# Two graph networks on one core: inputs turned on the host, and a new order of work in the first network

**Profiler page.** The page is one execution under the profiler, slowest core; times in us unless marked ns, Lnnn a source line. Parts: engine busy times, 40 slices in busy tenths (PEclk is TensorE's granted clock), DMA queues, the critical chain, the costliest instruction groups (busy, mean ns, idle before and its releaser), DMA issues. The chain is left out here.

```text
span 1861.9 us, 32065 instructions
## 1 busy us (share of the span) xinstructions
PE 1764.2 (95%) x10312; PEld 1662.8 (89%) x10312; DVE 1425.2 (77%) x3275; ACT 640.9 (34%) x1406; POOL 785.8 (42%) x866
## 2 busy tenths in 40 slices
PE   7999999999999999999789999999999999999994
PEld 6889989898898888889689999999999989999994
DVE  4676666757667676676758988989889898888987
ACT  3233233233332333343333333333333243342332
POOL 2244233233333342343235455545455455454543
PEclk9999999999999999999989999999999999999997
DMA  6011010100101001010120110101001010110100
GB/s 195 1 38 37 17 57 0 54 20 17 57 0 54 20 27 47 0 56 16 62 83 1 38 37 17 57 0 54 20 21 53 0 54 20 37 37 17 54 1 34
DMA packets 58400, 65.72 MB, mean 35 GB/s; under 512 B 18880, under 2 KB 58304, under 8 KB 58304
## 3 DMA queue, kind: packets, MB, share of 16 engines
q1 hardware_dynamic: 58304, 64.76, 11.1%
HBM read 39.58 MB, written 25.17 MB: 35 GB/s over the span
## 5 line engine op out<-in xcount | busy, mean ns | idle before, releaser
L981 PE MATMUL core_bank<-core_w,n_ht 128*128 128x384 f32 x3456 | 625.6, 337 | 16.1 <-DVE n_hs L1246 16.1
L981 PEld LDWEIGHTS core_bank<-core_w,n_ht 128*128 128x128 f32 x3456 | 597.2, 188 | 21.2 <-DVE n_hs L1246 21.2
L307 PE MATMUL core_bank<-n_ht,core_w 128*128 128x512 f32 x1728 | 404.8, 391 | 0.7 <-DVE n_ht L640 0.7
L307 PEld LDWEIGHTS core_bank<-n_ht,core_w 128*128 128x128 f32 x1728 | 324.6, 189 | 66.9 <-DVE n_ht L640 1.1
L1131 POOL TENSOR_TENSOR n_hl<-n_hb,n_hl 128x384 fp32r<-128x384 f32 x256 | 251.9, 1005 | 168.6 <-ACT n_hl L1059 166.1
L1059 ACT ACTIVATE n_hl<-n_hb 128x384 fp32r<-128x384 f32 x256 | 126.9, 523 | 440.4 <-DVE n_hb L1246 440.4
L647 DVE TENSOR_TENSOR n_n<-core_bank,n_n 128x512 fp32r<-128x512 f32 x192 | 128.0, 687 | 150.8 <-ACT n_n L413 133.3
L530 POOL TENSOR_TENSOR n_hl<-n_hb,n_hl 128x384 fp32r<-128x384 f32 x128 | 120.4, 941 | 246.7 <-ACT n_hl L429 218.5
L328 PE MATMUL core_bank<-core_w,n_ht 128*128 128x384 f32 x1152 | 217.3, 337 | 0.0
L413 ACT ACTIVATE n_n<-core_bank 128x512 fp32r<-128x512 f32 x192 | 112.9, 595 | 262.3 <-PE core_bank L307 262.3
L328 PEld LDWEIGHTS core_bank<-core_w,n_ht 128*128 128x128 f32 x1152 | 199.4, 188 | 2.5
(11 more groups left out here) (127 smaller groups left out, 2292.8 us busy)
## 6 DMA issues: line engine op xcount, KB each, us to landing
core_x<-in_x SPq DMA_DIRECT2D x16, 768.0 KB, 4.5
x<-core_o SPq DMA_DIRECT2D x16, 768.0 KB, 3.8
core_x<-x SPq DMA_DIRECT2D x16, 768.0 KB, 4.5
out<-core_o SPq DMA_DIRECT2D x16, 768.0 KB, 3.7
core_a<-in_adj SPq DMA_DIRECT2D x64, 64.0 KB, 3.5
n_raw<-in_L_gnn_W_lin SPq DMA_DIRECT2D x2, 576.0 KB, 7.4
n_raw<-in_L_gnn_Wl SPq DMA_DIRECT2D x2, 576.0 KB, 10.0
n_raw<-in_L_gnn_Wr SPq DMA_DIRECT2D x2, 576.0 KB, 6.8
```

What stands on the lines that cost most here:

```text
L307: last = pe.matmul(ps[:, :], lhsT=W[l][side][a][:, k, c * P:(c + 1) * P], rhs=HT[g][b][:, k, :], start=(k == 0 and j == 0), stop=(k == KC ...
L981: last = pe.matmul(ps[:, 0:D], lhsT=HT[g][:, a, c, t * P:(t + 1) * P], rhs=W[l][m][b][:, c, :], start=(c == 0 and j == 0), stop=(c == KC - ...
```

**Old kernel.**

| | before |
|---|---|
| time, median of 3 | 1863.62 us (1862.41 to 1863.7) |
| the profiled execution: its own time, its span | 1863.61 us, 1861.9 us |
| TensorE matmuls busy | 1764.2 us, 95% of the span |
| VectorE busy | 1425.2 us, 77% |
| ScalarE busy | 640.9 us, 34% |
| GpSimd busy | 785.8 us, 42% |
| first matmul of the first and of the second network's work | 8.67 us, 936.55 us |
| granted TensorE clock, mean | 0.983 |
| chain that ended last | TensorE 30%, issue 9%, VectorE 5% of the span |

**Task.**

```python
def _L0_gnn_ref(...):                       # first network
    for l in range(L):
        m_left = jnp.einsum('bsh,oh->bso', h, W_left[l])
        m_right = jnp.einsum('bsh,oh->bso', h, W_right[l])
        u_left = jnp.einsum('bih,bjh->bij', h, m_left) / temper
        u_right = jnp.einsum('bih,bjh->bij', h, m_right) / temper
        u = u_left * adj_tri + u_left * diag_mask + u_right * jnp.swapaxes(adj_tri, 1, 2)
        delta_exp_u = jnp.exp(u) * adj
        attention = delta_exp_u / (jnp.sum(delta_exp_u, axis=2, keepdims=True) + 1e-10)
        h_lin = jnp.einsum('bsh,oh->bso', h, W_lin[l]) + b_lin[l]
        h = jax.nn.relu(_layer_norm(jnp.matmul(attention, h_lin), ln_a[l], ln_b[l]))
    return h
...                                         # second network, each layer:
                u = jnp.einsum('bid,bjd->bij', h, h) / temper
                a = jax.nn.softmax(u, axis=-1)
                delta = a * adjacency_matrix
                attn = delta / (jnp.sum(delta, axis=-1, keepdims=True) + 1e-10)
                ctx = (attn * upper) @ hl + diag_a[..., None] * hs + (attn * lower) @ hr
                # hl, hs, hr = h @ wl.T + b_l, h @ ws.T + b_s, h @ wr.T + b_r
                h = jax.nn.relu(layer norm of ctx)
...
x = _layernorm(x + _L0_gnn_ref(x, adj, ...), axis=-1)
x = _layernorm(x + _L1_gnn_ref(x, adj, ...), axis=-1)
```

**Change tried.** The host now also hands over x turned (`x_t`), adjacency turned (`adj_t`) and four kinds of weights turned. In the first network the TensorE transposes of x, adjacency and weights are gone: x_t is loaded in three pieces into one buffer `F` and split from there. C of the last instance moves into the next step, between its N2 and N3, as for all other instances. The scores come behind two linear projections where they came behind one. The orders of VectorE, ScalarE, GpSimd and the DMA queue change with that. In the second network only the adjacency transposes and VectorE's copy of them are gone, and weights are split from their loads.

```diff
             def body(it, ...):                                  # TensorE
                     for i in range(KC):
                         project_scores(it, l, g, i)
-                    if k:
-                        combine(it, *divmod(k - 1, PAIR))
+                    if not none_before:
+                        combine(it if k else it - 1, *divmod((k - 1) % INST, PAIR))
                     for i in range(KC, 2 * KC):
                         project_scores(it, l, g, i)
                     project(it, l, g, 0)
+                    project(it, l, g, 1)
                     scores(it, l, g)
-                    project(it, l, g, 1)
                     project(it, l, g, 2)
-                    if k < INST - 1:
+                    if nl:
                         head(it, nl, ng)
-                        project(it, l, g, 3)
-                    else:
-                        project(it, l, g, 3)
-                        ...
-                            head(it + 1, nl, ng)
-                        combine(it, l, g)
+                    project(it, l, g, 3)
...
             def split_x(it, g, c):                              # ScalarE, new
+                if not (isinstance(it, int) and it == 0):
+                    act.wait_ge(bank_full, jobs.done(("H", LAYERS - 1, g, GT - 1), it - 1))
+                act.wait_ge(xt_in[c], (it * PAIR + g + 1) * 16)
+                act.activation(HT[g][0][:, c, :], F[:, c, :], ACT.Copy).then_inc(ht_hi, 1)
...
                     split_n(it, l, g)                           # ScalarE body
                     split_h(it, l, g, 0)
+                    split_h(it, l, g, 1)
+                    if not nl and not (k and last):
+                        for c in range(KC):
+                            split_x(it + (k == INST - 1), ng, c)
                     exps(it, l, g)
-                    split_h(it, l, g, 1)
                     split_h(it, l, g, 2)
...
                     if k == 0:                                  # GpSimd body
                         masks(it, 1)
-                    split_h(it, l, g, 3)
                     if k == INST - 1:
                         final_deviation(it, 0)
                         if not last:
                             masks(it + 1, 0)
-                        deviation(it, l, g)
+                    split_h(it, l, g, 3)
...
             def split_x(it, g, c):                              # VectorE, new
+                dve.wait_ge(ht_hi, (it * INST + g) * KC + (c + 1))
+                dve.tensor_tensor(HT[g][1][:, c, :], F[:, c, :], as_f32(HT[g][0][:, c, :]), ALU.subtract).then_inc(xt_lo, 1)
...
-                    split_n(it, l, g, 0)                        # VectorE body
-                    if k == 0 and not first:
-                        ended = finish(it, it - 1, LAYERS - 1, 1)
-                    for i in range(1, KC):
-                        split_n(it, l, g, i)
-                    if k:
-                        statistics(it, *divmod(k - 1, PAIR))
+                    for i in range(KC):
+                        split_n(it, l, g, i, ...)
+                    if not none_before:
+                        statistics(it, *before)
                     for i in range(KC, 2 * KC):
                         split_n(it, l, g, i)
-                    if k:
-                        ended = finish(it, it, *divmod(k - 1, PAIR))
-                    if k < INST - 1:
-                        add_bias(it, l, g, 0)
-                    if ended and k == 0:
-                        final_statistics(it, it - 1, 1, ended)
+                    if not none_before:
+                        ended = finish(it, *before)
+                    add_bias(it, l, g, 0)
+                    add_bias(it, l, g, 1)
+                    if not nl and not (k and last):
+                        for c in range(KC):
+                            split_x(it + (k == INST - 1), ng, c)
+                    if ended:
+                        final_statistics(it, before[0], before[2], ended)
                     mask_scores(it, l, g)
...
                     add_bias(it, l, g, 2)
...
-                    if ended and k:
-                        final_statistics(it, it, 0, ended)
...
+                    if nl:
+                        split_t(it, nl, ng)
+                    if ended:
+                        minus_mean(before[0], before[2])
+                    add_bias(it, l, g, 3, ...)
...
+    laid = {..., "x_t": rows.transpose(0, 3, 2, 1),              # host
+            "adj_t": np.asarray(inputs["adj"]).transpose(0, 2, 1)}
```

More of the change, by code:

```diff
@@ L32, with __init__ @@
 class Plan:
-    def __init__(self, body, last, head, skip_at=0):
+    def __init__(self, body, last, head, skips):
         self.jobs, self.body, self.last = len(body), body, last
-        self.ahead = body.index(head[0])
+        self.ahead = body.index(head[0]) if head else len(body)
         self.behind = len(body) - self.ahead - len(head)
         assert body[self.ahead:self.ahead + len(head)] == head
[L45 to L48, removed]
+        assert len(skips) == -len(body) % RING
+        skips = [body.index(name) for name in skips]
+        self.bank_of = {name: (p + sum(p >= s for s in skips)) % RING for p, name in enumerate(body)}
         self.need = {}
@@ L230, in store @@
                 sp.dma_start(og[step * PAIR + g], O[g][:, :, :]).then_inc(stored[g], 16)
-            for m in range(HEAD_MATS):
-                weight(m)
-            sp.wait_ge(made, MADE)
-            load(0, 0, first=True)
-            for m in range(HEAD_MATS, len(mats)):
-                weight(m)
+            for k in range(KC):
+                load_x_t(0, 0, k)
+                weight(0, k)
+            for m in range(1, HEAD_MATS):
+                for k in range(KC):
+                    weight(m, k)
+            sp.wait_ge(made, MADE)
+            blocks(A[0], ag[0], a_in[0])
+            blocks(AT[0], atg[0], a_in[0])
+            for c in range(KC):
+                sp.wait_ge(xt_lo, c + 1)
+                load_x_t(0, 1, c)
             for l in range(LAYERS):
@@ L240, in _ @@
                     sp.dma_start(dst[:, l], src[l].partition_broadcast(P)).then_inc(c_in, 16)
-            load(0, 1, first=True)
+            for m in range(HEAD_MATS, len(mats)):
+                for k in range(KC):
+                    weight(m, k)
+            blocks(A[1], ag[1], a_in[1])
+            blocks(AT[1], atg[1], a_in[1])
+            for g in range(PAIR):
+                load_x(0, g)
             for i in range(len(raw)):
-                sp.wait_ge(w_lo, i + 1)
+                sp.wait_ge(w_lo, (i + 1) * KC)
@@ L244, in _, with step @@
                 next_weight(i)
-            with sp.Fori(0, STEPS - 1, 1) as it:
-                for g in range(PAIR):
-                    load(it + 1, g)
-                    store(it, g)
+            def step(it):
+                sp.wait_ge(a_free[0], it + 1)
+                blocks(A[0], ag[(it + 1) * PAIR], a_in[0])
+                for c in range(KC):
+                    sp.wait_ge(xt_lo, (it * PAIR + 1) * KC + c + 1)
+                    load_x_t(it + 1, 0, c)
+                sp.wait_ge(a_free[1], it + 1)
+                blocks(A[1], ag[(it + 1) * PAIR + 1], a_in[1])
+                sp.wait_ge(p_done, it * (2 * INST) + 2 * INST)
+                blocks(AT[0], atg[(it + 1) * PAIR], a_in[0])
+                sp.wait_ge(x_free[0], it + 1)
+                load_x(it + 1, 0)
+                for c in range(KC):
+                    sp.wait_ge(xt_lo, (it * PAIR + 2) * KC + c + 1)
+                    load_x_t(it + 1, 1, c)
+                store(it, 0)
+                sp.wait_ge(p_done, it * (2 * INST) + 2 * INST + 2)
+                blocks(AT[1], atg[(it + 1) * PAIR + 1], a_in[1])
+                sp.wait_ge(x_free[1], it + 1)
+                load_x(it + 1, 1)
+                store(it, 1)
@@ L249, in _ @@
+            with sp.Fori(0, STEPS - 1, 1) as it:
+                step(it)
+            sp.wait_ge(a_free[0], STEPS)
+            blocks(A[0], atg[0], core.next_a_in)
+            for i in range(len(raw), len(core.next_mats)):
+                sp.wait_ge(core.next_w_lo, i - len(raw) + 1)
+                next_weight(i)
             sp.wait_ge(x_free[0], STEPS)
-            sp.wait_ge(a_free[0], STEPS)
             sp.wait_ge(stored[0], 2 * 16)
             sp.dma_start(X[0][:, :, :], og[0]).then_inc(core.next_x_in, 16)
-            for q in range(2):
-                sp.dma_start(A[0][q * NODES:(q + 1) * NODES, :, q * NODES:(q + 1) * NODES], ag[0][q]).then_inc(core.next_a_in, 16)
@@ L264, in _ @@
             pe.wait_ge(made, MADE)
[L265 to L272, removed]
             pe.wait_ge(bank_full, jobs.ahead)
@@ L280, in head, with weight_ready, project_scores @@
             def head(it, l, g):
-                if l == 0:
-                    pe.wait_ge(a_in[g], (it + 1) * 32)
-                    ps = start(("A", l, g, 0), it - (g == 0))
```

(144 more changed lines are left out.)

215 lines of the change are left out of this document (83 added, 132 removed).

**Predicted.** The prediction took TensorE to bound the first network: 1864 - 74 us of gains + 102 us of waits and slow matmuls at 14 boundaries = 1892, taken as 1888 us for some overlap, 8 times in 10 within 1840 to 1915.

**Effect.** Change in run time: +3.2%.

| | before | after |
|---|---|---|
| time, median | 1863.12 us (1862.41 to 1863.7, 4 runs) | 1923.11 us (1921.78 to 1926.07, 4 runs) |
| ratio to before | | 1.0322, 95% interval 1.031 to 1.0334 |
| profiled execution: its time, its span | 1863.61 us, 1861.9 us | 1926.07 us, 1924.3 us |
| first matmul of the second network | 936.55 us | 1000.41 us |
| granted TensorE clock, mean | 0.983 | 0.951 |

The account below looks back on a forecast made before the run.

Parts of the forecast that it names:

- TensorE bounds the first network: First network: its matmuls follow almost without a gap, so what leaves TensorE's queue or makes it wait moves the end.
- a chain through VectorE, GpSimd and ScalarE: Group ends: work ahead of masked scores delays ScalarE's first score copy, so the fourth combine waits 5.9 us at 14 boundaries.
- the price of slow matmuls at a boundary: At each of 14 boundaries: 1.4 us for matmuls slower after a wait, beside the 5.9 us wait; 102 us together.
- The waits and slow matmuls that would go: First network: score waits and slow scores covered by a second projection, 23 us; small waits before the step-ending combine, 7 us.
- The transposes: First network's loop: turning adjacency and x leaves TensorE, 1.66 us per group, all but the first of 16 groups; 25 us gained.
- The start: First projection: starts at about 6 us instead of 19.25, with x and first weights arriving turned, in pieces; 13 us gained.
- The change of networks and the second network: Between the networks and in the second, where VectorE and the load of x wait next: perhaps 6 us gained.
- overlap that did not show: Whole kernel: some overlap will remain, so the forecast took 1888 us instead of the summed 1892.

**Why the prediction was right in its direction and wrong in size.**

The main cause of the measured outcome, a time up from 1863.1 to 1923.1 us: in the two instances of each step in which a group of graphs has just been finished, VectorE's fixed order puts the split of x and the final statistics ahead of the masked scores. In the step shown these start 13.0 us after the first linear projection, where they started 5.9 us after it before. ScalarE then normalises ahead of its first score copy, and the last of the four combines in the next instance waits for that copy's bank. Each of 14 such boundaries costs 9.2 us, 129 in all. With the masked scores put first (with them the third bias, and ScalarE's exponentials ahead of its copies of x) the kernel took 1858.4 us; with only the normalisation moved behind the score copies, 1888.0 us; with both, 1828.0 us, which is 35 us below the kernel before. So the orders of VectorE and ScalarE cost at least 95 us (the last of these kernels still waits 21 us for the split of x), and the rest of the change, taken together, is a gain; no run parts the dropped transposes from the carried combine.

The prediction was 1888 us (1840 to 1915), slower. The direction was right, and by the mechanism that the forecast named, so not by luck; the measured 1923 lies above the range. Point by point:

- That TensorE bounds the first network, and that a chain through VectorE, GpSimd and ScalarE would make the fourth combine wait at 14 boundaries: right, shown by the three runs above. The forecast had the bank free 24.3 us after the first linear projection; it came free at 24.8 at the end of a step (134.16 against 109.32) and at 25.4 at the next boundary (169.17 against 143.74).
- The step that failed most is the price of slow matmuls at a boundary. The forecast was 7.3 us for each boundary: the fourth combine 5.9 us late, and 1.4 us for matmuls that run slower behind the wait; 102 us in all. The boundary shown measured 9.4 us, and the mean of the 14 is 9.2, 129 in all: the fourth combine is 6.6 to 7.2 us late, 6.9 in the mean, and it and the three projections behind it take 1.7 to 3.0 us longer than undisturbed ones, 2.3 in the mean. Parted another way, TensorE stands for 5.3 us at a boundary (74.6 us of waits in all), less than the 5.9 forecast, and its matmuls run slow for 3.9 us, where the forecast had 1.4. The forecast took the 1.4 from a single wait, behind which the scores ran 6.03 us in place of 4.58. Here TensorE stands three times in a row, for probabilities, for a bias's bank and for the projection's bank, with 3 and 6 matmuls between; the granted clock is 0.67 over this stretch and 0.73 over the three projections behind it. Over the 14 boundaries the slow matmuls took 55 us where the forecast had 20, and the waits 75 where it had 83: 27 us of the miss.
- The waits and slow matmuls that would go, 30 us: right by the trace. Between the second instance and the last linear projection the kernel before waited 23 us, and its scores ran 8 us longer behind five of these waits. But this stretch, 862.6 us, held 41 us more than 31 undisturbed instances of the changed kernel (25.1 us each, and 1.23 more in the 16 with transposes of h: 798 us) and 14 times 1.66 us of transposes of x and adjacency. Some 6 of the 10 us left over are in the place of the scores: an undisturbed instance with transposes of h took 26.5 us before (154.93 to 181.45) and takes 26.3 after (190.24 to 216.58). The rest stays open. The forecast had no term for these; its 30 us against the 41 are 11 us, which count in the other direction.
- The transposes, 1.66 us in each of 15 groups, 25 us: borne out. The step at full clock with both orders mended takes 103.8 us without its two waits of 1.5 us; the undisturbed step before takes 104.2 us without its waits of 1.1 us and its two transposes of 1.66.
- The start, 13 us: wrong by its second half. TensorE did start its projections at 5.62 in place of 19.25, but of the 13.6 us only 5.3 us were left at the second instance, and 1.7 of them are one group's transposes, which the forecast counts among its 15; so 3.6 were gained in place of 13. Only the loads of the first projection were looked at, not what drains its banks: VectorE waited for the constants first. With that wait moved to the first bias the kernel took 1915.4 us, 7.7 us less.
- The change of networks and the second network, 6 us of gain: it came out as 2.8 us of loss. The second network gained 1.5 us; its adjacency transposes are gone (0.43 us of TensorE in each of 16 groups), but TensorE's wait for the load of x in this network grew from 6.0 to 11.9 us: it reaches each load sooner, and the load doesn't come sooner. Between the networks 4.3 us were lost. There VectorE, with the last combine nearly there, takes a split of the next weights first and waits 4.04 us for ScalarE's copy, which stands behind the normalisation; no run tested this part.

```profile
978.62 1.36 DVE L598 TENSOR_TENSOR core_w<-n_raw,core_w 128x1152 fp32r<-128x1152 f32 x1 [4.04 <-ACT core_w L405]
```

Together: 27 - 11 + 9 + 9, and 4 us taken off for overlap that did not show, make 38 us. That is the distance between the forecast loss of 24 us and the 62.4 us between the two profiled executions; between the medians the miss is 35 us.

**What to carry to other kernels.**

When work moves from the bounding engine to the others, price the latency of the longest chain through their fixed orders, not their load: VectorE was 74% busy, and the loss came from what it did first. Follow such a chain to every bank and buffer that the bounding engine needs next; the last one that it reaches sets how late the engine comes. Where the chain makes TensorE stand several times in a row, the slow matmuls are a price of their own, which one taken from behind a single wait can miss: here 3.9 us in place of 1.4. An operation that nobody needs soon (statistics, a normalisation, a wait for constants) belongs behind the first one that the bounding engine's next bank hangs on, but the split that feeds its next operand has a deadline too: put last, it cost 21 us here.

**What the runs showed of the hardware.**

Short waits of TensorE did not all cost the same. Three in a row, 1.58, 1.54 and 1.86 us with 3 and 6 matmuls between them, came with a granted clock of 0.67 over 8.4 us and 0.73 over the next 8.5 us, where three projections took 8.48 us in place of 6.30. One of 1.74 us, with the masked scores first, left the clock at 1.00 and the projections at 6.30.

The split of x on VectorE, with both inputs in SBUF, doesn't have one price. The view of the tile in the kernel after (min, median, max in ns):

```profile
L603 DVE TENSOR_TENSOR n_ht<-n_f,n_ht x48: 677/693/1357, 4.3 to 880.5; 128x512 fp32r<-128x512 f32 x48
```

Three of them took 2.57 us together while GpSimd was in two splits of its own (2.35 us for a pair that took 1.84 us before the last combine), and 2.12 us in the kernel with the masked scores first, where they fall elsewhere in GpSimd's order; there the longest is 0.93 us, and the GpSimd split that starts beside them takes 1.50 us where about 1.0 is usual. The Trainium skill (SBUF — State Buffer, Who interferes with whom) says that a VectorE instruction with two SBUF inputs contends with a GpSimd instruction that reads SBUF; the trace agrees as far as these durations go. A power on GpSimd beside VectorE's split of weights took 2.04 us where 1.01 is usual, which fits as well.
